# Query products of chunks 2 to 7: seven block products for eight, over pairs of chunks

### Which function is being tuned?

```python
Q, K, V = x @ W1 + b1, x @ W2 + b2, x @ W3 + b3          # x: (16, 4096, 1024)
attn = softmax(Q @ K^T / sqrt(1024)); a = (attn @ V) @ W4 + b4
x = layernorm(x + a)
# then a linear layer with ternary weights and 8-bit activations, and again
x = layernorm(x + ffn(x))
```

### What was edited?

The query products of chunks 2 to 7 of each sequence are taken in three pairs of chunks. A and the pair of x are seen as 2x2 blocks, and four sums of blocks of A (S1 to S4, once for each sequence) and four of x (T1 to T4, five instructions for each pair) are formed in bf16 on VectorE. Seven products of blocks replace eight (Winograd's form). A pair is computed in two groups; a group has 14 products of 4 matmuls in six PSUM banks, which partly accumulate in the same bank: ScalarE copies the first product of a bank and empties one output, VectorE reads the banks in between and empties the other three with additions. Buffers not yet in use hold the sums and the partial results: `Wv` (first sequence) or a part of `VP` (second), and the two `r2b`. `bob` is no longer stored and reloaded, and the loads of x chunks 3 to 7 of the second sequence wait for other products. The diff, cut:

```diff
+        XS = [[Wv[:, 2 * i:2 * i + 2, :].rearrange("p a (z t) -> p (a z) t", z=2)
+               for i in range(4)],
+              [VP[:, 16 + 2 * i:18 + 2 * i, :].rearrange("p a (z t) -> p (a z) t", z=2)
+               for i in range(4)]]
+        S1, S2, S4, S3 = (AS[:, 0:4, :], AS[:, 4:8, :], AS[:, 8:12, :], A[:, 0:4, TBW:D])
+        p1b = [r2b[0][:, 0:TBW], r2b[0][:, TBW:D]]
+        r6b = [r2b[1][:, 0:TBW], r2b[1][:, TBW:D]]
+        r67 = [r67b[:, 0:TBW], r67b[:, TBW:D]]
+        BKA, BKB, BKC = (0, 4), (1, 3), (2, 5)
...
+            def proj_q7(b, g):
+                G, P = b * NWG + g, b * 3 + g // 2
+                k0 = 2 + 2 * (g // 2)
+                c0, c1 = slice(k0 * TBW, k0 * TBW + TBW), slice((k0 + 1) * TBW,
+                                                               (k0 + 2) * TBW)
+                T1, T2, T3, T4 = XS[b]
+                mc = [slice(m * 128, m * 128 + 128) for m in (2 * (g % 2), 2 * (g % 2) + 1)]
+                md = [slice(TBW + m * 128, TBW + m * 128 + 128)
+                      for m in (2 * (g % 2), 2 * (g % 2) + 1)]
+
+                def product(bank, left, right, start, stop):
+                    for c in range(4):
+                        mm = e.matmul(ps[:, bank, :], left(c), right(c),
+                                      start=(start and c == 0), stop=(stop and c == 3),
+                                      skip_group_check=True)
+                    mm.then_inc(w_mm, 1)
+
+                e.wait_ge(x_ld[k0], 16 * (b + 1))
+                e.wait_ge(x_ld[k0 + 1], 16 * (b + 1))
+                for i in range(2):
+                    if g > 0:
+                        e.wait_ge(w_ac, 4 * (G - 1) + 3 + i)
+                    elif i == 0:
+                        e.wait_ge(q_ev, NQP * (b + 1) - 3)
+                    elif b == 0:
+                        e.wait_ge(c_dv, 1)
+                        e.wait_ge(u_ac, 2)
+                    else:
+                        e.wait_ge(o_ev, b * NST * 2)
+                    product(BKA[i], lambda c: A[:, c, mc[i]], lambda c: xT[:, c, c0],
+                            True, False)
+                e.wait_ge(as_dv, 4 * b + 2)
+                e.wait_ge(t_dv, 5 * P + 2)
+                for i in range(2):
+                    if g > 0:
+                        e.wait_ge(w_dv, 10 * (G - 1) + 7 + i)
+                    else:
+                        e.wait_ge(q_ev, NQP * (b + 1) - 2 + 2 * i)
+                    product(BKB[i], lambda c: S2[:, c, mc[i]], lambda c: T2[:, c, :],
+                            True, False)
+                for i in range(2):
+                    e.wait_ge(w_ac, 4 * G + 1 + i)
+                    product(BKA[i], lambda c: A[:, 4 + c, mc[i]],
+                            lambda c: xT[:, 4 + c, c0], False, True)
+                e.wait_ge(as_dv, 4 * b + 4)
+                e.wait_ge(t_dv, 5 * P + 3)
+                for i in range(2):
+                    e.wait_ge(w_dv, 10 * G + 1 + i)
+                    product(BKB[i], lambda c: S3[:, c, mc[i]], lambda c: T3[:, c, :],
+                            False, False)
+                e.wait_ge(t_dv, 5 * P + 4)
+                for i in range(2):
+                    if g > 0:
+                        e.wait_ge(w_dv, 10 * (G - 1) + 9 + i)
+                    elif i == 0:
+                        e.wait_ge(q_ev, NQP * (b + 1) - 1)
+                    product(BKC[i], lambda c: S1[:, c, mc[i]], lambda c: T1[:, c, :],
+                            True, False)
+                e.wait_ge(t_dv, 5 * P + 5)
+                for i in range(2):
+                    e.wait_ge(w_dv, 10 * G + 3 + i)
+                    product(BKB[i], lambda c: A[:, 4 + c, md[i]], lambda c: T4[:, c, :],
+                            False, True)
+                for i in range(2):
+                    e.wait_ge(w_dv, 10 * G + 5 + i)
+                    product(BKC[i], lambda c: S4[:, c, mc[i]],
+                            lambda c: xT[:, 4 + c, c1], False, True)
...
             for b in range(B):
-                for k in range(NTB):
-                    if b == 0 or k >= 2:
-                        proj_q(b, k)
+                if b == 0:
+                    proj_q(0, 0)
+                    proj_q(0, 1)
+                for g in range(NWG):
+                    proj_q7(b, g)
...
+            def a_sums(b, which):
+                if b > 0 and which == 0:
+                    e.wait_ge(a_ld, 16)
+                    e.wait_ge(pv_mm, b * NST * 8)
+                if which == 0:
+                    e.tensor_tensor(out=S1, in0=A[:, 0:4, TBW:D], in1=A[:, 4:8, TBW:D],
+                                    op=ADD).then_inc(as_dv, 1)
+                elif which == 1:
+                    e.wait_ge(as_dv, 4 * b + 1)
+                    e.tensor_tensor(out=S2, in0=S1, in1=A[:, 0:4, 0:TBW],
+                                    op=SUB).then_inc(as_dv, 1)
+                elif which == 2:
+                    e.wait_ge(as_dv, 4 * b + 2)
+                    e.tensor_tensor(out=S4, in0=A[:, 4:8, 0:TBW], in1=S2,
+                                    op=SUB).then_inc(as_dv, 1)
+                else:
+                    e.wait_ge(p_mm, b * NPG + NQP)
+                    e.wait_ge(a_st, 16)
+                    e.tensor_tensor(out=S3, in0=A[:, 0:4, 0:TBW], in1=A[:, 0:4, TBW:D],
+                                    op=SUB).then_inc(as_dv, 1)
+
+            def x_sums(b, pi, which):
+                P, k0 = b * 3 + pi, 2 + 2 * pi
+                B11, B21 = (xT[:, 0:4, k0 * TBW:k0 * TBW + TBW],
+                            xT[:, 4:8, k0 * TBW:k0 * TBW + TBW])
+                B12, B22 = (xT[:, 0:4, (k0 + 1) * TBW:(k0 + 2) * TBW],
+                            xT[:, 4:8, (k0 + 1) * TBW:(k0 + 2) * TBW])
+                T1, T2, T3, T4 = XS[b]
+                last = 14 * (b * NWG + 2 * pi - 1)
+                if which == 0:
+                    e.wait_ge(x_ld[k0], 16 * (b + 1))
+                    e.wait_ge(x_ld[k0 + 1], 16 * (b + 1))
+                    if pi > 0:
+                        e.wait_ge(w_mm, last + 4)
+                    e.tensor_tensor(out=T2, in0=B22, in1=B12, op=SUB).then_inc(t_dv, 1)
+                    e.wait_ge(t_dv, 5 * P + 1)
+                    e.tensor_tensor(out=T2, in0=T2, in1=B11, op=ADD).then_inc(t_dv, 1)
+                elif which == 1:
+                    if pi > 0:
+                        e.wait_ge(w_mm, last + 8)
+                    e.tensor_tensor(out=T3, in0=B22, in1=B12, op=SUB).then_inc(t_dv, 1)
+                elif which == 2:
+                    if pi > 0:
+                        e.wait_ge(w_mm, last + 10)
+                    e.tensor_tensor(out=T1, in0=B12, in1=B11, op=SUB).then_inc(t_dv, 1)
+                else:
+                    if pi > 0:
+                        e.wait_ge(w_mm, last + 12)
+                    e.wait_ge(t_dv, 5 * P + 2)
+                    e.tensor_tensor(out=T4, in0=B21, in1=T2, op=SUB).then_inc(t_dv, 1)
+
+            def q_out7(b, g):
+                G, k0 = b * NWG + g, 2 + 2 * (g // 2)
+                K0, K1 = b * NTB + k0, b * NTB + k0 + 1
+                u0, u1 = (k0 % 4) * 2, ((k0 + 1) % 4) * 2
+                more = g % 2 == 1 and g < NWG - 1
+                ms = (2 * (g % 2), 2 * (g % 2) + 1)
+                for i in range(2):
+                    e.wait_ge(w_mm, 14 * G + 3 + i)
+                    e.wait_ge(w_ac, 4 * G + 1 + i)
+                    if G > 0:
+                        e.wait_ge(w_dv, 10 * (G - 1) + 9 + i)
+                    e.tensor_tensor(out=r6b[i], in0=ps[:, BKB[i], :], in1=p1b[i],
+                                    op=ADD).then_inc(w_dv, 1)
+                if more:
+                    x_sums(b, g // 2 + 1, 0)
+                for i in range(2):
+                    e.wait_ge(w_mm, 14 * G + 7 + i)
+                    e.tensor_tensor(out=r67[i], in0=ps[:, BKB[i], :], in1=p1b[i],
+                                    op=ADD).then_inc(w_dv, 1)
+                if more:
+                    x_sums(b, g // 2 + 1, 1)
+                e.wait_ge(q_st[u1 + 1], 16 * (K1 // 4))
+                for i in range(2):
+                    e.wait_ge(w_mm, 14 * G + 9 + i)
+                    e.wait_ge(w_dv, 10 * G + 3 + i)
+                    e.scalar_tensor_tensor(out=QTr[(k0 + 1) % 4][:, 4 + ms[i], :],
+                                           in0=ps[:, BKC[i], :],
+                                           scalar=cb[:, 4 + ms[i]:5 + ms[i]], op0=ADD,
+                                           in1=r67[i], op1=ADD).then_inc(w_dv, 1)
+                if more:
+                    x_sums(b, g // 2 + 1, 2)
+                e.wait_ge(q_st[u0 + 1], 16 * (K0 // 4))
+                for i in range(2):
+                    e.wait_ge(w_mm, 14 * G + 11 + i)
+                    e.scalar_tensor_tensor(out=QTr[k0 % 4][:, 4 + ms[i], :],
+                                           in0=ps[:, BKB[i], :],
+                                           scalar=cb[:, 4 + ms[i]:5 + ms[i]], op0=ADD,
```

(138 more changed lines are left out.)

### What did one profiled run look like?

One profiled execution on the slowest core, in us unless ns is written; L12 is line 12 of the kernel. 1 busy time (PEld: TensorE's weight loads), 2 busy tenths in 40 slices (PEclk: granted clock), 3 DMA queues, 4 the chain that ended last, 5 costly groups with the idle time before them and its releaser, 6 DMA issues.

```text
span 2546.8 us, 33006 instructions; the slowest of 8 cores (2541.5 to 2546.8 us)
## 1 busy us (share of the span) xinstructions
PE 2503.3 (98%) x11626; PEld 1133.0 (44%) x11626; DVE 1416.7 (56%) x2988; ACT 451.7 (18%) x555; POOL 117.4 (5%) x162
## 2 busy tenths in 40 slices
PE   7999999999999999999999999999999999999997
PEld 3444444444444444444444444444444444444443
DVE  1424546666666666666640234566666666666666
ACT  1011021111211112221123101211111111111111
POOL 2000000000000000000000000000000000000000
PEclk9999999999999999999999999999999999999998
DMA  9943233333333333333669102333333333333332
GB/s 156 183 120 114 65 83 84 83 83 83 83 84 83 83 83 83 83 85 85 118 150 180 53 1 50 76 86 84 92 88 87 86 86 90 88 83 83 83 79 62
DMA packets 404258, 230.25 MB, mean 90 GB/s; under 512 B 342784, under 2 KB 377600, under 8 KB 403584
## 3 DMA queue, kind: packets, MB, share of 16 engines
q1 hardware_dynamic: 367632, 150.53, 26.0%
q0 software_dynamic: 36320, 75.51, 14.3%
q10 hardware_dynamic: 144, 2.10, 0.2%
HBM read 114.31 MB, written 55.05 MB: 66 GB/s over the span
## 4 chain that ended last, share of the span: by engine, by line
PE 96%; DMA 2%; DVE 1%; ACT 0%; issue 0%; POOL 0%; DVEq 0%; ACTq 0%; POOLq 0%; SPq 0%
PE ps L247 35%; PE ps L221 34%; PE ps L207 9%; PE ps L234 9%; PE ps L192 7%; DMA xT<-xf 1%; PE ps L266 1%; DMA w2s<-w2t 1%; PE ps L154 1%; ACT Pb L597 0%; DVE scor L411 0%; PE ps L141 0%; PE ps L175 0%; PE ps L274 0%; DMA aqT<-aqb 0%
## 5 line engine op out<-in xcount | busy, mean ns | idle before, releaser
L221 PE MATMUL ps<-xT,qtt 128*128 128x512 bf16 x4096 | 904.0, 379 | 3.7 <-DVE VP L351 1.9
L247 PE MATMUL ps<-VP,PT 128*128 128x512 bf16 x4096 | 894.5, 379 | 0.0
L221 PEld LDWEIGHTS ps<-xT,qtt 128*128 128x128 bf16 x4096 | 400.5, 98 | 487.9 <-issue 5.6
L247 PEld LDWEIGHTS ps<-VP,PT 128*128 128x128 bf16 x4096 | 400.7, 98 | 483.3
L411 DVE TENSOR_SCALAR_CACHE_REDUCE scor<-ps 128x1024 f32<-128x1024 f32 x256 | 312.7, 1222 | 326.0 <-PE ps L221 317.5
L597 ACT ACTIVATE Pb<-scor,stats 128x4096 bf16<-128x4096 f32 x64 | 237.4, 3709 | 598.0 <-DVE stats L485 598.0
L234 PE MATMUL ps<-wqT,aqT 128*128 128x512 fp8e4 x1024 | 233.7, 382 | 10.4 <-DMA aqT<-aqb 10.4
L192 PE MATMUL ps<-xT,A 128*128 128x512 bf16 x1024 | 223.5, 381 | 4.4 <-ACT VP L615 2.4
L207 PE MATMUL ps<-Wv,xT 128*128 128x512 bf16 x1024 | 221.5, 379 | 0.0
L531 DVE SCALAR_TENSOR_TENSOR attn<-ps,stats,r2b 128x512 f32<-128x512 f32 x128 | 96.1, 751 | 205.6 <-PE ps L247 192.7
L579 ACT ACTIVATE stats<-stats,epsln 128x1 f32<-128x1 f32 x64 | 18.8, 294 | 1047.2 <-DVE stats L431 1047.2
(11 more groups left out here) (80 smaller groups left out, 932.9 us busy)
## 6 DMA issues: line engine op xcount, KB each, us to landing
r2b<-xt POOLq DMA_DIRECT2D x64, 512.0 KB, 4.7
out<-x SPq DMA_DIRECT2D x64, 512.0 KB, 2.9
xT<-xf POOLq DMA_DIRECT2D x16, 1024.0 KB, 32.5
qts<-VP SPq DMA_DIRECT2D x32, 512.0 KB, 13.5
qtt<-qts POOLq DMA_DIRECT2D x64, 256.0 KB, 5.0
r2b<-wt SPq DMA_DIRECT2D x16, 512.0 KB, 4.0
PT<-Pb SPq DMA_TRANSPOSE x256, 3.1
w1s<-w1t POOLq DMA_DIRECT2D x4, 512.0 KB, 15.8
```

The source lines that it names most:

```text
L221: mm = e.matmul(ps[:, j % 4, :], qtt[:, i % 2, c, :], xT[:, c, j * TBW:(j + 1) * TBW], start=(c == 0), stop=(c == 7))
L247: mm = e.matmul(ps[:, 4 + h, :], PT[:, c, :], VP[:, c, h * TBW:(h + 1) * TBW], start=(c == 0), stop=(c == NST - 1))
```

### How fast was the old version?

| | |
|---|---|
| time, three runs | 2547.98, 2847.74 and 2880.66 us (median 2847.74) |
| the profiled execution | 2548.31 us, span 2546.8 us on its slowest core |
| spans of the eight cores | 2541.5 to 2546.8 us, granted TensorE clock 0.996 to 0.997 |
| TensorE busy | 2503.3 us, 98% of the span |
| VectorE busy | 1416.7 us, 56% |
| ScalarE busy | 451.7 us, 18% |
| chain that ended last | TensorE 96%, of it query products 7% (L192) |

### What did the forecast say?

TensorE was taken to set the end: 20.7 us gained, 11 us lost (6 at the start, 2 for chunk 5, 3 in the second sequence), giving 2538 us beside the profiled 2548.3 us, range 2529 to 2554 us.

### Faster or slower?

The edit hardly moved the run time (-0.39%).

The changed kernel took 2537.71 us (median of 7 runs) against 2548.0 us (7 runs of the kernel before beside it). The ratio is 0.9961, 95% interval 0.9951 to 0.9971: 9.9 us less, between 7.4 and 12.5 us (the two medians differ by 10.3 us).

A forecast was written before the change was run, and what follows sets the result against it.

The forecast's parts named there:

- The gain term: Query products on TensorE: 96 of 768 matmuls dropped at 0.216 us each, so 20.7 us come off the path.
- The price of a sum: Block sums of 2048 elements on VectorE: between 1.4 and 2.4 us each, the low end taken for bf16.
- The rival: Sums on VectorE at 2.4 us each: 26 us lost in all, about 2564 us; no chance of its own given.
- Slack inside a pair: Query products: most of a pair's five sums hide beside them; four groups carrying sums stall TensorE under a microsecond each.
- The start: First group of the first sequence: six sums (8 us) against 5.2 us of products, and chunk 3 needed; 6 us lost.
- Chunk 5 of the first sequence: Load of x chunk 5 in the first sequence's query products: 2 us lost.
- The second sequence: Query products of the second sequence, whose loads of x crowd together: 3 us lost.

### Why was the prediction right, and where its terms were off?

**The main cause.** 96 of 768 matmuls left, 20.7 us at 0.216 us each, and about half came back as waits of TensorE: 3.2 us (1.8 and 1.4) at the start of the first sequence, for VectorE's sums, and 8.3 us in the second, for one late chunk of x (5.3 us of waiting, 3.0 us of slower products behind it). The kernel before, on the core traced, had a wait of 2.0 us there for another chunk, which went. 20.7 - 3.2 - 8.3 + 2.0 = 11.2 us, and the stages of the query products in the two traces show 6.8 + 4.2 = 11.0 us. The time fell from 2548.0 to 2537.71 us, a ratio of 0.9961 (0.9951 to 0.9971), which is 9.9 us; the forecast was 2538 us, from 20.7 us gained and 11 us lost.

**The gain term held.** With no block sums at all, and all products, banks and readings in place, the ratio was 0.9923 (0.9908 to 0.9939), 19.6 us; 20.7 us would be 0.9919. So the products gave what their count said, and what was lost hangs on making the sums.

**The price of a sum came out below its bounds.** The forecast put a sum of 2048 bf16 elements between 1.4 and 2.4 us, from rows of other work, and took the low end. It measured 1.22 us. That two sources in SBUF had cost 1.22 us for half as many f32 elements said nothing on bf16. The Trainium skill, VectorE: DVE Perf Modes, section "Side-by-side: where the cycles go for N=2048 bf16", gives about 1224 ns for that length at two elements a cycle; the trace agrees (1221 and 1226 ns). A rule or row for the very type would have closed that end of the range.

**The rival was real, and its condition was not met.** The forecast named one way to a slower kernel: sums at 2.4 us each would bring it near 2564 us. With every sum formed twice the ratio was 1.0095 (1.0077 to 1.0113), 24 us over the kernel before. TensorE waited up to 4.5 us at a time, 17.8 us in all in the first sequence and 17.2 us in the second, and its granted clock was 0.73 over the start of the first and 0.96 over the three pairs behind it, which the forecast had not counted.

**Slack inside a pair: right.** The forecast was under a microsecond of stall for each of the four groups that carry sums. In the first sequence there is none, 67.50 us for 312 products, 0.216 us each; in the second there is one wait, which was for a chunk of x and not for VectorE's work: with the reload of the value weights 26 us later, 336 products ran in 72.52 us without a break.

**The start: right step, half the size.** 6 us were put down for the start of the first group, for six sums with 5.2 us of products to cover them and for chunk 3; 3.2 us were measured. Sums at 1.22 us shorten the queue, and TensorE waited for chunk 3 on only two of the eight cores, 2.8 and 2.2 us. The forecast that chunk 3 lands near 83 us thus had something in it, but from a weak reading: the first chunk need not have landed at 52 us, since TensorE only came to it then.

**Chunk 5 of the first sequence: 0 for 2 us. The second sequence: 8.3 for 3 us.** On the traced core these two terms and the start nearly cancel: 11 us lost were forecast, 11.5 us came. That the total was right to a microsecond is in part luck. The 2 us for chunk 5 were not baseless: no core of the traced execution lost them, but with the reload later, which leaves the first sequence as it was, the slowest of the eight cores lost 2.0 us in just this place. What the prediction lacked for the second sequence was the sum of what the DMA engines had to move. VectorE asked for chunk 5 16 us after the first block product of that sequence, where plain products came to it after three chunks of 13.8 us, and the 2 MB of value weights are reloaded just then. With that reload issued 26 us later chunk 5 landed in 13.3 us for 22.0, the wait and the fall of the clock went, and the ratio was 0.9934 (0.9913 to 0.9956). The early asking is the other half: with no sums and the reload in its old place chunk 5 took 22.0 us again, and nothing waited for it. The Trainium skill, DMA: Bandwidth & Descriptors, section "Queues, rings and completion order", says that each DMA engine takes packets in turn from all queues that have work; the trace agrees in so far as a reload on one queue held up a load on another.

**The wait can also be moved instead of removed.** With the x loads allowed earlier, chunk 5 was in time and the products ran in the same 72.52 us, but the time stayed (0.9960, 0.9946 to 0.9975): the loads now ran beside the transpose of the last activations, which took 14.9 us for 3.1, and TensorE waited and slowed there.

What is left open: whether the 0.0011 between the later reload and no sums is the 3.2 us of the start. The size fits (2.8 us), but the intervals overlap, single cores lost some 2 us to late chunks in either run, and the start alone was not tried.

### What carries over to other kernels?

A product saved is a product gained only if its operands come as early as the faster schedule wants them: grouping work over pairs asks for the second half of the pair one step sooner, so add up what the DMA engines must move up to that moment, transfers for later stages included, and put those behind. When a wait goes and the time stays, look for the same loss at the neighbours of the transfer that was moved. Price an operation from a row of the same types, and check the order on the helping engine: with the sums doubled VectorE stopped TensorE at 82% busy.

### What did the runs show of the hardware that was not expected?

One wait of TensorE cost more than its length. Behind 5.3 us of waiting the granted clock was 0.64 over the next 7 us and the products lost 3.0 us; behind 3.6 us (the late transpose) 16 products took 6.45 us for 3.45, nearly the 1.2 GHz level in place of 2.4. Yet waits of 1.8 and 1.4 us in close succession left it at 1.00, and so did 3.3 us for chunk 5 on another core of the changed kernel. Of two waits of about the same length ahead of the same 32 products one (2.8 us) was followed by 7.07 us at 1.00 and another (2.4 us, in the kernel before) by 8.75 us at 0.80. The length of a wait alone does not tell what the clock will do.

A transpose on the DMA engines can be held up by loads of x. It took 3.1 us with one load of 1 MB issued 0.6 us behind it, and 14.9 us with such a load issued 3.2 us ahead of it and another 0.3 us behind it.
